# Layer tail, ternary feed-forward and W2 product of a two-block transformer kernel rearranged

### What does this kernel compute?

```python
x = x + cross_attention_0(layernorm(x), ctx)                 # x: 2 x 1024 x 256, ctx: 2 x 77 x 256
# ternary feed-forward, 256 -> 1024 -> 256
q(x)  = clip(round(x * 127 / max|row|), -128, 127) * max|row| / 127
w(W)  = clip(round(W / mean|W|), -1, 1) * mean|W|
h     = silu(q(xn) @ w(Wg)) * (q(xn) @ w(Wu));   x = x + q(h) @ w(Wd)
x = x + cross_attention_1(layernorm(x), ctx)                 # causal, with an output projection
for i in range(6):
    x = attn_layer(shift_tokens(x), Wqkv[i], ..., Wo[i]) + x # 16 heads of 64, windows of 64, rotary
    # feed-forward, 256 -> 2 x 682 -> 256
    xn = layernorm(shift_tokens(x)) * g + bln
    a, gate = split(xn @ W1[i] + b1[i], 2)
    x = a * gelu(gate) @ W2[i] + b2[i] + x
return x0 + x                                                # all in float32
```

### What does the change do?

In the ternary stage a row is scaled and rounded in one pass (multiply by the step, add the rounding constant), without the two clips; the constant is taken off again in ScalarE's copy out of PSUM, so that the transposes are fp32 and one PSUM buffer of two banks replaces two of one. The small factors move to GpSimd.

In the six layers the W2 product becomes three fp32r passes: ScalarE makes hidden_hi and w2_hi, VectorE hidden_lo, GpSimd w2_lo. The six chunks of a tile run on TensorE behind the previous tile's W2; those of the first tile run inside the last attention step. Chunks go in the order 0, 1, 4, 5, 2, 3. W1 is split by GpSimd in three pieces instead of one, and the load of the next layer's Wo moves to the sync queue.

```diff
+FORDER = (0, 1, 4, 5, 2, 3)
 # ternary stage, VectorE
-                then_next(dve.tensor_scalar(peak[i][seq][:], peak[i][seq][:], 1e-5, None, ALU.max))
-                then_next(dve.reciprocal(inverse[i][seq][:], peak[i][seq][:]))
-                then_next(dve.tensor_scalar(steps[i][seq][:], inverse[i][seq][:], 127.0, None, ALU.mult))
-                then_next(dve.tensor_scalar(x, x, steps[i][seq][:], 127.0, ALU.mult, ALU.min))
-                then_next(dve.tensor_scalar(x, x, -128.0, ROUND, ALU.max, ALU.add))
-                for n in ((0, 1), (2,))[i]:
-                    last = dve.tensor_scalar(factor[n][seq][:], peak[i][seq][:], 1.0 / 127.0, mean[:, n:n + 1],
...
-                dve.tensor_scalar(xq[seq][:], xn[seq][:], -ROUND, None, ALU.add).then_inc(xq_ready[seq], 1)
+                dve.tensor_scalar(unit[i][seq][:], peak[i][seq][:], 1e-5, 1.0 / 127.0, ALU.max, ALU.mult)\
+                    .then_inc(unit_made[i][seq], 1)
...
+                dve.reciprocal(steps[i][seq][:], unit[i][seq][:]).then_inc(steps_made[i][seq], 1)
...
+                dve.tensor_scalar(x, x, steps[i][item.seq][:], ROUND, ALU.mult, ALU.add)\
+                    .then_inc(rounded[i][item.seq], 1)
 # ternary stage, ScalarE
-                act.activation(hq[seq][:], h[seq][:], ACT.Identity, bias=minus_round[:]).then_inc(hq_ready[seq], 1)
...
+                act.activation(hqT[seq][:].rearrange("p c n -> p (c n)"), turned[:, :, :].rearrange("p b n -> p (b n)"),
+                               ACT.Identity, bias=minus_round[:]).then_inc(hqT_copied[seq], 1)
 # layers, VectorE, feed-forward step
+                        if f % 2:
+                            dve.wait_ge(hidden_led[g], this)
+                            dve.wait_ge(z_ready[1], before)
+                            dve.tensor_tensor(hidden_lo[0:FS, f - 1:f + 1, :], hidden[0:FS, f - 1:f + 1, :],
+                                              hidden_hi[0:FS, f - 1:f + 1, :].bitcast(F32), ALU.subtract)\
+                                .then_inc(hidden_split[g], 1)
 # layers, ScalarE, last attention step
                     copy_kT(item)
+                    if not following:
+                        act.wait_ge(ffn_w_loaded, (layer + 1) * DMA)
+                        act.activation(w1_hi_cols[:, :], fw[:, 0:W1_COLS], ACT.Copy).then_inc(w1_hi_done, 1)
+                        scaled_xnT(first_xn_bank, layer_tiles, layer_tiles + 1, first_xnT)
+                        leading_xnT(layer_tiles, layer_tiles + 1, first_xnT)
...
                     exponentials(item, 0)
 # layers, ScalarE, feed-forward step, after gelu
+                        if f % 2:
+                            act.wait_ge(gated[g], chunks[1])
+                            act.wait_ge(z_ready[1], before)
+                            act.activation(hidden_hi[0:FS, f - 1:f + 1, :], hidden[0:FS, f - 1:f + 1, :], ACT.Copy)\
+                                .then_inc(hidden_led[g], 1)
                     if following is not None:
-                        scaled_xnT(xn_bank, this, following)
+                        scaled_xnT(xn_bank, this, following, xnT)
+                        leading_xnT(this, following, xnT)
 # layers, TensorE: the last attention step, whole
+                def last_step(previous, item):
...
+                    turn_k(item)
...
+                    output(previous, 0, 2)
+                    pe.wait_ge(kT_copied[seq], this)
+                    scores(item, 0, whole=True)
+                    turn_xn(first_xn_bank, tile)
+                    scores(item, 1, whole=True)
+                    pe.wait_ge(probs_ready[0][seq], this)
+                    turn(1, probs[:, 0].rearrange("p i n -> p (i n)"), probsT_ready[0][seq])
+                    pe.wait_ge(xnT_split, tile)
+                    pe.wait_ge(w1_lo_done, pieces[0])
+                    hidden_chunk(0, chunks_before)
...
+                    values(item, 0).then_inc(o_ready[0][seq], 1)
...
+                    turn(2, probs[:, 1].rearrange("p i n -> p (i n)"), probsT_ready[1][seq])
+                    hidden_chunk(1, chunks_before)
...
+                    values(item, 1).then_inc(o_ready[1][seq], 1)
+                    output(previous, 1, 2)
+                    pe.wait_ge(o_normed[seq], this)
+                    turn(1, values_sum.rearrange("p h d -> p (h d)"), oT_ready[seq])
+                    pe.wait_ge(w1_lo_done, pieces[1])
+                    for f in FORDER[2:4]:
+                        hidden_chunk(f, chunks_before)
...
+                    output(item, 0, 1)
...
+                    for f in FORDER[4:6]:
+                        hidden_chunk(f, chunks_before)
 # layers, TensorE, feed-forward step
-                            last = mm(z_bank[seq], hidden[0:n, f, seq * P:(seq + 1) * P], w2[0:n, f, :],
-                                      start=(f == 0), stop=(f == FCH - 1))
+                            mm(z_bank[seq], hi, w2_hi[0:n, f, :], start=first, stop=False, **kw)
+                            mm(z_bank[seq], hi, w2_lo[0:n, f, :], start=False, stop=False, **kw)
+                            last = mm(z_bank[seq], lo, w2_hi[0:n, f, :], start=False, stop=end, **kw)
...
+                    if following is not None:
+                        pe.wait_ge(xnT_split, following)
+                        for f in FORDER:
+                            hidden_chunk(f, chunks_done)
```

More of the change, by code:

```diff
@@ L654, in _, with first_norm, dequantise @@
             pool.memset(minus_round[:], -ROUND).then_inc(consts_made, 1)
[L655 to L660, removed]
+            pool.wait_ge(consts_made, 4)
+            start_counts(pool, factored)
+            def first_norm(item):
+                seq = item.seq
+                inverse_std(pool, moments[seq], epsilon[:], half_power[:], rstd[seq][:], moments_ready[seq],
+                            xn_ready[seq], rstd_step[seq], item.before, item.this)
+            def dequantise(i, item):
+                seq = item.seq
+                pool.wait_ge(unit_made[i][seq], item.this)
+                for n in ((0, 1), (2,))[i]:
+                    last = pool.tensor_tensor(factor[n][seq][:], unit[i][seq][:], mean[:, n:n + 1], ALU.mult)
+                last.then_inc(factored[i][seq], 1)
+            pipeline(pool, (0, lambda item: dequantise(1, item)), (3, first_norm),
+                     (3, lambda item: dequantise(0, item)))
         @block.vector
         def _(dve):
-            start_counts(dve, moments_ready, xn_ready, xq_ready, h_ready, added)
-            start_counts(dve, row_step, counts=STEPS)
+            start_counts(dve, moments_ready, xn_ready, peaked, unit_made, steps_made, h_ready, added)
+            start_counts(dve, rounded)
             start_counts(dve, added)
-            dve.tensor_copy(ident16[:], ident[:]).then_inc(consts_made, 1)
             done = [0]
@@ L807, in gate_and_up, with turn_h @@
                     last.then_inc(ready[item.seq], 1)
-            def turn_hq(item):
-                pe.wait_ge(hq_ready[item.seq], item.this)
-                pe.wait_ge(hqT_copied[item.seq], item.before)
+            def turn_h(item):
+                pe.wait_ge(rounded[1][item.seq], item.this)
+                pe.wait_ge(hqT_copied[item.last_seq], item.last)
                 for c in range(IC):
-                    last = tr(turned[item.seq][:, c * P:(c + 1) * P], hq[item.seq][:, c * P:(c + 1) * P], ident16[:])
-                last.then_inc(hqT_ready[item.seq], 1)
+                    last = tr(turned[:, c // 4, (c % 4) * P:(c % 4 + 1) * P], h[item.seq][:, c * P:(c + 1) * P], ident[:])
+                last.then_inc(hT_ready[item.seq], 1)
             def down(item):
@@ L903, in local_layers @@
             .rearrange("p (c s n) -> p c s n", c=KC, s=SEQS)
+        first_xnT = work[:, 0:KC * SEQS * P].rearrange("p (c s n) -> p c s n", c=KC, s=SEQS)
         gate = work[:, :].rearrange("p (f n) -> p f n", f=FCH)
-        hidden = probsT_halves[:, :, :, :].rearrange("p h i n -> p (h i n)")[:, 0:FCH * SEQS * P]\
-            .rearrange("p (f n) -> p f n", f=FCH)
+        hidden = gate
+        hidden_hi, hidden_lo = [nc.alloc_sbuf_tensor_at(f"hidden_{part}", [P, FCH, SEQS * P], F32R, offset=at)
+                                for part, at in (("hi", probsT_at), ("lo", oT_at))]
         pairs = [ctx.enter_context(nc.psum_tensor(f"pair{g}", [P, 2, 512], F32)) for g in range(3)]
@@ L959, in local_layers @@
         wo_lo_done = sem("wo_lo_done")
-        ones_made = sem("ones_made")
+        hidden_led, hidden_split = [[sem(f"hidden_{n}{g}") for g in range(3)] for n in ("led", "split")]
+        w2_hi_done, w2_lo_done = sem("w2_hi_done"), sem("w2_lo_done")
         attn_added = sems("attn_added")
@@ L975, in local_layers @@
         stream_final = sems("stream_final")
-        CONSTS = 6 + 5 * SEQS
+        CONSTS = 7 + 5 * SEQS
         LOAD = 3 * DMA
@@ L1054, in _ @@
                 layer_end = sp.snap(layer_tiles + TILES)
```

(174 more changed lines are left out.)

155 lines of the change are left out of this document (76 added, 79 removed).

### Where does the old version spend its time?

One profiled execution on the slowest core, in us unless ns is written; L12 is line 12 of the kernel. 1 busy time (PEld: TensorE's weight loads), 2 busy tenths in 40 slices (PEclk: granted clock), 3 DMA queues, 4 the chain that ended last, 5 costly groups with the idle time before them and its releaser, 6 DMA issues. The chain is left out here.

```text
span 3463.7 us, 79891 instructions
## 1 busy us (share of the span) xinstructions
PE 3081.5 (89%) x30460; PEld 2650.7 (77%) x30460; DVE 2181.8 (63%) x3536; ACT 1644.5 (47%) x2580; POOL 1305.8 (38%) x1626
## 2 busy tenths in 40 slices
PE   6754968999989998989998999999899989899987
PEld 5523757887878887978888888879788879788886
DVE  5697646767447775467774477764477754676743
ACT  3533534555445554345554355554455544455542
POOL 0001334444234444244443344442344432444422
PEclk9877989999999999999999999999999999999998
DMA  3000010001110001110002100011100011100022
GB/s 124 0 36 0 11 44 21 20 20 29 55 54 20 20 19 49 43 51 20 20 16 62 59 21 20 20 30 58 53 20 20 18 52 45 44 20 20 15 65 77
DMA packets 87484, 120.61 MB, mean 35 GB/s; under 512 B 12974, under 2 KB 71354, under 8 KB 83642
## 3 DMA queue, kind: packets, MB, share of 16 engines
q1 hardware_dynamic: 73434, 66.54, 6.4%
q10 hardware_dynamic: 13792, 49.99, 5.5%
HBM read 61.30 MB, written 4.19 MB: 19 GB/s over the span
## 5 line engine op out<-in xcount | busy, mean ns | idle before, releaser
L1124 POOL TENSOR_TENSOR rot<-rot,sin_part 128x1024 f32<-128x1024 f32 x192 | 457.3, 2382 | 535.0 <-DVE rot L1222 535.0
L1131 POOL TENSOR_TENSOR rot<-rot,inverse 128x1024 f32<-128x1024 f32 x192 | 365.6, 1904 | 21.3
L1459 ACT ACTIVATE probs<-probs 128x1024 f32<-128x1024 f32 x192 | 203.4, 1059 | 353.1 <-DVE probs L1246 353.1
L1605 PE MATMUL pair<-wqkv_hi,x_hi 128*128 128x512 f32 x768 | 323.1, 421 | 38.5 <-issue 30.5
L1580 ACT ACTIVATE work<-pair,fw 114x256 f32<-114x256 f32 (+1 forms) x288 | 136.5, 474 | 419.8 <-PE pair L1793 381.4
L1791 PE MATMUL pair<-x_hi,w_hi 128*114 128x256 f32 (+1 forms) x1152 | 330.6, 287 | 0.0
L1793 PE MATMUL pair<-x_hi,w_lo 128*114 128x256 f32 (+1 forms) x1152 | 323.4, 281 | 0.0
L1792 PE MATMUL pair<-x_lo,w_hi 128*114 128x256 f32 (+1 forms) x1152 | 323.0, 280 | 0.0
L1607 PE MATMUL pair<-wqkv_hi,x_lo 128*128 128x512 f32 x768 | 304.6, 397 | 0.0
L1606 PE MATMUL pair<-wqkv_lo,x_hi 128*128 128x512 f32 x768 | 302.7, 394 | 0.0
L1410 ACT ACTIVATE work<-pair 128x1024 f32<-128x1024 f32 x192 | 195.2, 1017 | 225.8 <-PE pair L1607 225.8
(11 more groups left out here) (240 smaller groups left out, 8601.2 us busy)
## 6 DMA issues: line engine op xcount, KB each, us to landing
V<-V ACTq DMA_DIRECT2D x96, 260.0 KB, 2.9
probs<-in_attn_w SPq DMA_DIRECT2D x48, 384.0 KB, 3.1
fw<-in_ffn_w ACTq DMA_DIRECT2D x6, 2140.0 KB, 8.2
xs<-stream SPq DMA_DIRECT2D x194, 64.0 KB
xs<-stream SPq DMA_DIRECT2D x194, 63.5 KB
layer_tables<-in_rope SPq DMA_DIRECT2D x7, 1024.0 KB, 6.0
attn_rest<-in_attn_w ACTq DMA_DIRECT2D x6, 1152.0 KB, 5.4
xs<-stream SPq DMA_DIRECT2D x194, 0.5 KB
```

The source lines that it names most:

```text
L1124: pool.tensor_tensor(rot[i][:], rot[i][:], sin_part[i][:], ALU.add).then_inc(rotated[i][seq], 1)
L1131: pool.tensor_tensor(rot[i][:], rot[i][:], inv.to_broadcast([P, HEADS, HD]), ALU.mult)\
L1605: mm(out, hi[:, c, :], w_hi[:, c, :], start=(c == 0), stop=False)
```

### How fast was the old version?

| what | PE busy | DVE busy | ACT busy | POOL busy | PE clock |
|---|---|---|---|---|---|
| whole span, 3463.7 us | 3081.5 us | 2181.8 us | 1644.5 us | 1305.8 us | |
| ternary stage, 240 to 260 us | 12.61 | 18.69 | 8.17 | 1.48 | 0.77 |
| attention, 820 to 840 us | 19.68 | 14.79 | 10.95 | 10.31 | 1.00 |
| end of attention, 840 to 860 us | 17.01 | 13.87 | 9.98 | 10.28 | 1.00 |
| start of feed-forward, 880 to 900 us | 19.26 | 6.97 | 5.71 | 4.74 | 0.91 |
| feed-forward, 940 to 960 us | 20.00 | 9.09 | 6.66 | 6.40 | 1.00 |

### What did the forecast say?

Each part had its own limit: TensorE without gaps in feed-forward tiles, TensorE idling in the layer tail, VectorE 93% busy in the ternary stage. 3468 - 22 - 42 - 33 = 3371 us, range 3335 to 3408 us.

### What happened to the run time?

The edit saved 2.4% of the run time.

The changed kernel takes 3385.84 us (median of four runs, 3382.98 to 3390.17) against 3469.47 us for the kernel before, timed beside it: a ratio of 0.9763, 95% interval 0.9746 to 0.978, or 83.6 us less. The profiled execution took 3387.09 us, its span is 3384.7 us. The forecast was 3371 us, 3335 to 3408.

The account below looks back on a forecast made before the run.

Parts of the forecast that it names:

- 33 us from the ternary stage: Ternary feed-forward, VectorE busy 93%: removed passes are 2.3 us per item; counted as 2.1 x 16 = 33 us gained.
- 22 us from the feed-forward tiles: Six layers' feed-forward tiles: shorter W2 passes, partly offset by later x_lo; 0.45 us per tile, 48 x 0.45 = 22 us.
- 42 us from the layer tail: Layer tail: six chunks of the first tile fill TensorE's idle gaps; 7 us x 6 = 42 us gained.
- Queueing on ScalarE will eat a part: Layer tail: first tile's last chunk ends near 885 us instead of 893.6, less some ScalarE queueing; 7 us taken.

### Why the prediction held its range, and where it failed

The change gained 83.6 us where 97 us were forecast; the direction and the range held. The forecast was a sum of three terms, 33 us from the ternary stage, 22 us from the feed-forward tiles and 42 us from the layer tail; the first was too small, the last too large, and the second came out only because two errors cancelled.

- **The main cause of the gain is VectorE in the ternary stage.** It was busy 93% of the stage before and after; 2.3 us of passes went for each of 16 items (a tile of one sequence), and the stage went from 165.3 to 128.3 us. With the old stage put back alone the kernel took 3424.4 us against 3385.8, 38.6 us more. With only the second pass over h put back on VectorE, ScalarE and TensorE left as changed, it took 3401.1 us, and an item 0.73 us longer for a pass of 0.69 us. The forecast was 33 us; it kept 2.1 us of the 2.3 per item as a margin that was not needed.
- **Steady feed-forward tiles: the mechanism was right, the size small.** The forecast said that W2 in three passes would be shorter, and that x_lo, the low half of the next tile's input, pushed back by the copy of the last hidden pair, would take part of it. The trace shows both: x_lo is the last wait, 0.16 us after W2 has ended, and a tile takes 13.47 us instead of 14.11. That is 0.64 us against 0.45. But it was multiplied by 48, where only 36 tiles are steady: the first and the last tile of a layer are not. That 36 x 0.64 = 23 us comes so near the forecast's 22 is luck. With W2 as a plain matmul the kernel took 3396.6 us, so the three passes are worth 10.8 us net; the longer chain of copies and subtractions costs the rest at the first and the last tile of each layer.
- **The layer tail is the step that failed.** The first tile's six chunks fill gaps of TensorE in the last attention step. The forecast took 7 us per layer for it, from the end of the first tile's last chunk, which is indeed 7.5 us earlier. It stopped counting there. From that chunk to the second tile TensorE needs 8.56 us, where a steady tile needs 4.85, because VectorE adds the last attention output and takes statistics before it gates chunks whose gelu is already there. Only 4.4 us are left. With the gating put ahead of that addition the distance is 5.04 us and the kernel takes 3373.5 us, 12.3 us less (5 us by the ratios to the kernel before, which ran 5 us faster beside it; the feed-forward of a layer is 2.5 us shorter in the trace). "Queueing on ScalarE will eat a part" named the wrong engine: the queue was VectorE's.
- **The layer's end was not in the sum.** From the first gelu of a layer's last tile to the next layer's first projection it takes 13.86 us instead of 12.55 (means of the five ends). There is no next tile whose chunks hide anything, and TensorE, once its short W2 passes are through, starts the next layer's projection only after a gap. One end of the changed kernel, and one with W2 put back as a plain matmul:

```profile
2396.35 0.28 PE L1886 MATMUL small<-w_hi,hidden_lo 114*128 114x256 f32 x1
2398.46 0.47 PE L1641 MATMUL pair<-wqkv_hi,x_hi 128*128 128x512 f32 x1 [1.83 <-issue]
...
2405.52 0.47 PE L1614 MATMUL pair<-wqkv_hi,x_hi 128*128 128x512 f32 x1 [0.28 <-issue]
```

  The gap is 1.6 to 2.0 us at the five ends, and before the change it was at most 0.25 us. With W2 alone put back as a plain matmul it is at most 0.37 us and the end takes 12.64 us, so it comes with the three passes. The trace names no releaser for it, and why the passes bring it stays open; five such ends cost 7 us.
- **What keeping TensorE fed is worth.** With the first tile's chunks put behind the last attention output the kernel took 3407.7 us, 21.9 us more. Part of the price is probably the clock: TensorE ran ten microseconds at 0.50 of full speed (1.2 GHz) there after waiting for ScalarE, while with the chunks in place the clock was low for about four (0.57 from 2274 to 2278 us); and the last attention output, with less TensorE work ahead of it, still came 0.9 us later. No run changed the clock alone. The Trainium skill, "TensorE: Matmul & The Clock Gate", section "Part 1: The HAM clock gate (the "warmup" mystery)", describes two levels, half rate when idle and full rate under sustained work; the traces show these two levels, 0.50 and 1.00.

The stages add up: 37 us from the ternary stage, 6 x 4.4 = 26 from the tails, 36 x 0.64 = 23 from the steady tiles, less 7 at the ends, make 79 us, beside 79.0 between the two spans and 83.6 between the medians. The runs that undo one part each (38.6, 10.8 and 21.9) make 71.3 us by their times and 88 us by their ratios to the kernel before, against 83.6 and 82 us; they bracket the gain and do not tell whether a part of it is missing. The new order of the chunks and the earlier loads were not tried alone.

### What carries over to other kernels?

Where one engine is busy over 90% of a stage, count its passes: each one taken away or put back moved the stage by its full length, and the pass that also left ScalarE did not show. When work is pulled forward into the gaps of an earlier step, follow the chain past it to the next point where the bottleneck starts, and read each engine's program order there: an instruction that waits for the old step, standing ahead of the consumers of the pulled-forward work, gives much of it back. And do not multiply a steady tile's gain by all tiles; price the first and the last apart.

### What did the runs show of the hardware that was not expected?

A subtraction on VectorE took over three times as long while GpSimd was subtracting too. In the last attention step of each of the six layers x_lo, the low half of a tile's input, needs 2.44 us, and in the other 42 tiles the same instruction, 128 x 512 out of SBUF, needs 0.69 us. GpSimd was making the low half of W1 then, in three pieces, of which the last two are shown on their own:

```profile
2271.84 2.44 DVE L1382 TENSOR_TENSOR x_lo<-work,x_hi 128x512 fp32r<-128x512 f32 x1 [0.36 <-ACT x_hi L1594]
...
2269.54 6.74 POOL L1197 TENSOR_TENSOR w_lo<-fw,w_hi 128x912 fp32r<-128x912 f32 x3 [1.60 <-ACT w_hi L1547]
...
2271.63 2.11 POOL L1197 TENSOR_TENSOR w_lo<-fw,w_hi 128x904 fp32r<-128x904 f32 x1
...
2273.69 2.58 POOL L1197 TENSOR_TENSOR w_lo<-fw,w_hi 128x912 fp32r<-128x912 f32 x1
...
2274.56 0.53 PE L1750 MATMUL pair<-x_hi,w_hi 128*114 128x256 f32 x1 [0.67 <-DVE x_lo L1382]
```

TensorE's first chunk waits 0.67 us for it. The Trainium skill, "SBUF — State Buffer", section "Who interferes with whom", says that a VectorE instruction with two SBUF inputs contends with a GpSimd instruction that reads SBUF, over a shared port pair that it calls an exclusive lock. The trace agrees: x_lo, begun at 2271.84 us, is under way while GpSimd's second piece is (2271.63 to 2273.74) and ends 0.54 us after it, at 2274.28; the third piece, begun beside it, takes 2.58 us where the first two took 2.13 and 2.11. Splitting W1 in one piece was not tried in this place.
